# Attention with 16 heads of one batch per block, eight PSUM banks in new roles and one copy of q, k and v

### What is the reference?

```python
def _attn(x, ctx, Wq, Wk, Wv, Wo, bo):       # x: 16x128x128, ctx: x itself or 16x120x96
    q = (x @ Wq).reshape(b, n, HEADS, DHEAD)
    k = (ctx @ Wk).reshape(b, m, HEADS, DHEAD)
    v = (ctx @ Wv).reshape(b, m, HEADS, DHEAD)
    sim = jnp.einsum('bihd,bjhd->bhij', q, k) * scale
    attn = jax.nn.softmax(sim, axis=-1)
    out = jnp.einsum('bhij,bjhd->bihd', attn, v).reshape(b, n, INNER)
    return out @ Wo + bo
...
x = x + _attn(_ln(x), ...)                   # a feed-forward: x = x + gelu(_ln(x) @ w1 + b1) @ w2 + b2
```

### What was edited?

TensorE's program of a group becomes two halves, one for each batch. A half runs the transposes of two pairs, then the scores of two pairs, then the values of two pairs, so that all 16 heads of a batch go through one kind of matmul before the next; all eight chunks of q and k for the next group stand between the two halves, and v and the output projections stand behind the second. There are now four banks of scores and two pairs of banks for transposes; the first pair also holds the weighed values, the second also projections, y and transposed rows. q, k and v have one copy. ScalarE takes q and k chunks 5, 6 and 7 and VectorE 0 to 4 (before: 0, 3, 6 and the rest); the exponentials come four quads at a time. Ahead of the first group of an attention, four quads of scores are issued instead of six. In the thin stages the order of heads is changed so that an output copy covers 128 partitions and half of the columns. The group before a feed-forward and the gated feed-forward use the new banks in a matching order, and so does the start of an attention behind a feed-forward, whose chunks rotate over three banks.

The diff of the tiles and of GpSimd's program:

```diff
-        qkT = sb("qkT", [128, 2, CH, 2 * GN])
-        v_sb = sb("v_sb", [128, 2, GB, INNER])
+        qkT = sb("qkT", [128, CH, 2 * GN])
+        v_sb = sb("v_sb", [128, GB, INNER])
...
-        score_ps = [psum(f"score_ps{i}", [128, 4, 128]) for i in range(3)]
-        pT_both = psum("pT_both", [128, 2, 512])
-        pT_ps = [pT_both[:, i, :].rearrange("p (a b) -> p a b", a=4) for i in range(2)]
-        o_ps = psum("o_ps", [128, 512])
-        y_ps = psum("y_ps", [128, 512])
-        qk_ps = psum("qk_ps", [128, 512])
-
-        def score_bank(q):
-
-            return score_ps[0 if q % 2 == 0 else 1 + q // 2 % 2]
-
-        def qk_bank(c):
-
-            return (qk_ps, o_ps, y_ps, qk_ps, y_ps, o_ps, qk_ps, y_ps)[c]
+        score_ps = [psum(f"score_ps{i}", [128, 4, 128]) for i in range(4)]
+        pT_both = [psum(f"pT_both{pair}", [128, 2, 512]) for pair in range(2)]
+        av_ps = [pT_both[0][:, i, :] for i in range(2)]
+        free_ps = [pT_both[1][:, i, :] for i in range(2)]
+        y_ps, rows_ps = free_ps
+
+        def qk_bank(a, c):
+
+            if a.thin:
+                return (free_ps[0], free_ps[1], av_ps[0], flat(score_ps[0]))[c]
+            return (free_ps[0], free_ps[1], av_ps[0], av_ps[1], free_ps[0], free_ps[1],
+                    flat(score_ps[0]), flat(score_ps[1]))[c]
 
...
                 def group(g, par, last_pair, last, part=None):
                     Q = a.number * 64 + g * QUADS
                     b = nxt if last else a
-                    on = isinstance(b, Attention)
-                    normalise(Q + 6, 6, a.keys)
-                    normalise(Q + 7, 7, a.keys)
                     if part is not None and following is not None:
                         split_part(following, part, par)
-                    if on:
-                        normalise(Q + 8, 8, b.keys)
-                        normalise(Q + 9, 9, b.keys)
+                    for q in range(4, 8):
+                        normalise(Q + q, q, a.keys)
                     bias_ahead(a.stage, g, last_pair, nxt)
-                    if on:
-                        for q in range(10, 14):
```

More of the change, by code:

```diff
@@ L54, in __init__, with by_act, qk_count, qk_step @@
         self.counts = CH // self.chunks
[L56 to L66, removed]
+    def by_act(self, c, first=False):
+        return c in ((3,) if self.thin else (3, 5, 7) if first else (5, 6, 7))
+    def qk_count(self, c, first=False):
+        mine = [k for k in range(self.chunks) if self.by_act(k, first) == self.by_act(c, first)]
+        if c == mine[-1]:
+            return ACT_QK if self.by_act(c, first) else DVE_QK
+        return mine.index(c) + 1
+    def qk_step(self, c, first=False):
+        same = [k for k in range(c) if self.by_act(k, first) == self.by_act(c, first)]
+        return self.qk_count(c, first) - (self.qk_count(same[-1], first) if same else 0)
     def qk_by_act(self, g):
-        return (self.number * NG + g) * len(ACT_CHUNKS)
+        return (self.number * NG + g) * ACT_QK
     def qk_by_dve(self, g):
-        return (self.number * NG + g) * len(DVE_CHUNKS)
+        return (self.number * NG + g) * DVE_QK
     def head_of(self, quad, h):
@@ L77, in head_of, with value_of, out_cols @@
         return (h, self.space * j) if self.thin else (4 * (j // 2) + h, self.space * (j % 2))
-    def halves_of(self, quad):
-        return [self.head_of(quad + odd, h) for h in range(4) for odd in range(2)]
+    def value_of(self, quad, h):
+        pair, odd = quad % 4 // 2, quad % 2
+        return (2 * pair + h // 2, self.space * (2 * (h % 2) + odd)) if self.thin else (4 * pair + h, self.space * odd)
+    def out_cols(self, h):
+        block = h // 2 if self.thin else h
+        return slice(block * S, block * S + S)
 class FeedForward:
@@ L232, in first_qk_bank @@
         def first_qk_bank(c):
[L234 removed]
+            return (av_ps[0], av_ps[1], rows_ps)[c % 3]
         def hidden_bank(g, c):
[L239 to L244 removed]
@@ L444, in normalise_first @@
             def normalise_first(a):
-                for q in range(6):
+                for q in range(4):
                     normalise(a.number * 64 + q, q, a.keys)
@@ L559, in evacuate_pT, with qk @@
                 act.wait_ge(pT_in_psum, Q + 2)
+                both = pT_both[q // 2 % 2]
                 dst = pT[0:keys, q % 4:q % 4 + 2, :, :].rearrange("p q h (half s) -> p half (q h) s", half=2)
-                nc.scalar.activation(dst, pT_both[0:keys, :, :].rearrange("p half (n s) -> p half n s", s=64),
+                nc.scalar.activation(dst, both[0:keys, :, :].rearrange("p half (n s) -> p half n s", s=64),
                                      ACT.Copy).then_inc(pT_ready, 2)
             def first_group(a):
-                Q, n = a.number * 64, a.number * 32
+                Q = a.number * 64
+                def qk(c):
+                    if c < a.chunks:
+                        evacuate_qk(a, 0, c, first_qk_bank(c), True)
                 nc.scalar.activation(warm[:, :], half[:, 0:1], ACT.Exp)
-                evacuate_qk(a, 0, 0, 0, first_qk_bank(0))
-                evacuate_qk(a, 0, 0, 3, first_qk_bank(3))
+                qk(3)
                 exponentials(Q, 0, a.keys)
[L572 to L581, removed]
+                qk(5)
+                qk(7)
+                for q in range(1, 4):
+                    exponentials(Q + q, q, a.keys)
             def attention(a, nxt):
-                def group(g, par, last):
+                def group(g, last):
                     Q = a.number * 64 + g * QUADS
@@ L623, in attention @@
                 with act.Fori(0, NG // 2 - 1) as p:
[L624 to L627, removed]
+                    group(p * 2, False)
+                    group(p * 2 + 1, False)
+                group(NG - 2, False)
+                group(NG - 1, True)
             def take_biases(f):
@@ new lines, in group @@
+                    for q in range(8, 12):
+                        row_max(Q + q, q, b.keys)
+                    evacuate_out(a, n + 2, 2)
+                    evacuate_out(a, n + 3, 3)
+                    evacuate_v(b, v_after, 0, free_ps[0])
+                    inverse_sum(Q + 8, 8)
+                    if b.thin:
+                        evacuate_v(b, v_after + 2, 2, free_ps[1])
+                    else:
+                        evacuate_v(b, v_after + 1, 1, free_ps[1])
+                    inverse_sum(Q + 9, 9)
```

466 lines of the change are left out of this document (189 added, 277 removed).

### Where does the old version spend its time?

One profiled execution on the slowest core, in us unless ns is written; L12 is line 12 of the kernel. 1 busy time (PEld: TensorE's weight loads), 2 busy tenths in 40 slices (PEclk: granted clock), 3 DMA queues, 4 the chain that ended last, 5 costly groups with the idle time before them and its releaser, 6 DMA issues.

```text
span 2926.6 us, 97289 instructions
## 1 busy us (share of the span) xinstructions
PE 2816.0 (96%) x33408; PEld 2523.2 (86%) x33408; DVE 2052.4 (70%) x5244; ACT 2161.4 (74%) x8512; POOL 1331.7 (46%) x1480
## 2 busy tenths in 40 slices
PE   6999999999999999999999999999899999999998
PEld 5998887887888888889988888988789888898888
DVE  5777766676776777667777767777677777777775
ACT  4777767868967777667777577777577777677775
POOL 3444455535534444454444344444344443444332
PEclk9999999998999999999999999999999999999999
DMA  4000000001000000000000000000000000000000
GB/s 111 0 4 3 0 1 12 0 5 33 18 19 1 22 9 0 26 9 1 23 9 16 11 10 0 30 1 18 17 1 22 9 0 23 12 0 1 2 0 16
DMA packets 39469, 36.42 MB, mean 12 GB/s; under 512 B 13008, under 2 KB 33744, under 8 KB 39088
## 3 DMA queue, kind: packets, MB, share of 16 engines
q1 hardware_dynamic: 39216, 33.14, 4.3%
HBM read 32.09 MB, written 1.05 MB: 11 GB/s over the span
## 4 chain that ended last, share of the span: by engine, by line
PE 88%; DVE 5%; issue 3%; ACT 3%; DVEq 0%; DMA 0%; POOL 0%; SPq 0%; ACTq 0%
PE o_ps L1073 15%; PE score_ps L1048 15%; PE y_ps L1086 13%; PE pT_both L1062 9%; PE qk_ps L1017 6%; PE qk_ps L1019 5%; PE qk_ps L1018 5%; PE y_ps L1017 3%; PE o_ps L1017 2%; PE o_ps L1019 2%; PE o_ps L1018 2%; PE y_ps L1019 2%; PE y_ps L1018 2%; PE y_ps L1282 2%; ACT probs L552 2%
## 5 line engine op out<-in xcount | busy, mean ns | idle before, releaser
L435 POOL TENSOR_TENSOR probs<-probs,rinv 128x480 f32<-128x480 f32 (+1 forms) x896 | 901.0, 1014 | 1172.0 <-DVE rinv L785 1171.0
L552 ACT ACTIVATE probs<-score_ps,negmax 128x128 f32<-128x128 f32 (+1 forms) x3584 | 1248.2, 375 | 95.7 <-DVE negmax L780 95.7
L552 ACT ACTIVATION_READ_ACCUMULATOR probs<-score_ps,negmax 128x1 f32 x3584 | 787.8, 220 | 0.0
L780 DVE TENSOR_REDUCE negmax<-score_ps 128x4 f32<-128x480 f32 (+1 forms) x896 | 569.6, 668 | 192.0 <-PE score_ps L1048 189.3
L561 ACT ACTIVATE pT<-pT_both 128x1024 f32<-128x1024 f32 (+1 forms) x448 | 463.5, 1035 | 216.2 <-PE pT_both L1062 215.9
L1048 PE MATMUL score_ps<-qkT 64*128 64x120 f32 (+3 forms) x7168 | 504.5, 281 | 15.2 <-ACT probs L552 12.4
L1073 PE MATMUL o_ps<-pT,v_sb 120*64 120x128 f32 (+3 forms) x7168 | 491.2, 279 | 21.2 <-ACT pT L561 11.5
L1073 PEld LDWEIGHTS o_ps<-pT,v_sb 120*64 120x64 f32 (+3 forms) x7168 | 380.6, 133 | 104.2 <-issue 48.3
L1048 PEld LDWEIGHTS score_ps<-qkT 64*128 64x128 f32 (+1 forms) x7168 | 440.9, 189 | 25.7 <-ACT probs L552 9.8
L1086 PEld LDWEIGHTS y_ps<-wo_sb,outT 128*128 128x128 f32 x3328 | 405.3, 192 | 35.9 <-issue 15.9
L1086 PE MATMUL y_ps<-wo_sb,outT 128*128 128x128 f32 x3328 | 410.9, 276 | 11.2 <-issue 6.2
(11 more groups left out here) (139 smaller groups left out, 5059.7 us busy)
## 6 DMA issues: line engine op xcount, KB each, us to landing
w_raw<-L_xattn_w_qkv SPq DMA_DIRECT2D x12, 512.0 KB, 4.3
w_raw<-L_xattn_w_kv SPq DMA_DIRECT2D x8, 384.0 KB, 5.4
wo_sb<-L_xattn_w_sa_o SPq DMA_DIRECT2D x8, 256.0 KB
w_raw<-L_xattn_w_q SPq DMA_DIRECT2D x4, 512.0 KB, 3.9
wo_sb<-L_xattn_w_ca_o SPq DMA_DIRECT2D x8, 256.0 KB
obias<-out_biases SPq DMA_DIRECT2D x1, 1408.0 KB, 14.3
w_raw<-L_xattn_Wq SPq DMA_DIRECT2D x2, 512.0 KB, 4.6
wo_sb<-L_xattn_Wo SPq DMA_DIRECT2D x4, 256.0 KB
```

The lines of the kernel that those rows point to most:

```text
L435: nc.gpsimd.tensor_tensor(p, p, r, ALU.mult).then_inc(probs_ready, 1)
L552: e = nc.scalar.activation(probs[:, q % 4, h, 0:keys], score_bank(q)[:, h, 0:keys], ACT.Exp, bias=negmax[:, q % 4, h:h + 1], accum_out=sum ...
L780: nc.vector.tensor_reduce(negmax[:, q % 4, :], score_bank(q)[:, :, 0:keys], AX.X, ALU.max, negate=True).then_inc(negmax_ready, 1)
```

### What were the times without the change?

| what | value |
|---|---|
| time, median of 3 runs | 2925.57 us (2923.6 to 2931.3) |
| profiled execution: its own time / span | 2928.36 us / 2926.6 us |
| granted TensorE clock, mean | 0.992 |
| TensorE busy (matmul) | 2816.0 us, 96% |
| ScalarE busy | 2161.4 us, 74% |
| VectorE busy | 2052.4 us, 70% |
| GpSimd busy | 1331.7 us, 46% |
| TensorE's share of the chain that ended last | 88% |
| one self-attention group, 2202.62 to 2226.10 us | 23.48 us |
| busy in it: TensorE / ScalarE / VectorE / GpSimd | 23.48 / 18.25 / 16.48 / 12.04 us |
| mean of one normalisation of a quad (GpSimd) | 1014 ns |
| mean of one copy of a q and k chunk / of an output (VectorE) | 679 / 683 ns |

### Did it help?

Faster: a run takes 0.63% less time than it did.

The change takes 2912.59 us, median of 5 runs (2905.39 to 2912.66), against 2930.65 us of the kernel before, timed beside it: a ratio of 0.9937, 95% interval 0.9919 to 0.9955. It is faster by 0.6%, clear of the noise but within the 2% that count as "same" here; forecast were 2,850 us. The profiled execution after took 2905.39 us and the one before 2928.36, so the traces differ by 23 us where the medians differ by 18.

A forecast was written before the change was run, and what follows sets the result against it. TensorE was taken to bound the attention groups. From about 2,925 us, less 123 for fewer changes of matmul kind, plus 45 for waits and 5 for attention starts, came 2,852; it predicted 2,850 us, range 2,795 to 2,910.

The forecast's parts named there:

- The price of a change of kind: TensorE in a group: each round of values, transposes, scores costs 0.55 us beyond its work; two fewer rounds save 1.1 us.
- Waits in the full groups: TensorE waiting in each group for exponentials, reciprocal and normalisation before the second half's transposes: 0.4 us a group, 45 us.
- The start of an attention: Starts of eight attentions, with three banks: 2 us lost at each, less some 10 us from waits that vanish.
- 112 groups alike: The 1.1 us saved in one group, times 112 groups (14 attentions of 8), gives 123 us.
- eight projections of 0.72 us: TensorE's projections that, with 4 us of scores and values, cover 6 us of exponentials, a reciprocal and a 1.01 us normalisation.
- The way to be slower that it named: One copy of q, k, v stalls each half 0.9 us on ScalarE or VectorE: about 3,005 us; slower 0.10.

### Why was the prediction wrong?

It forecast 2,850 us (2,795 to 2,910), 75 us faster; the change measured 2912.59, 18 us faster than the kernel before. Its direction was right, its size was not: a quarter of the gain came.

**Main cause.** The full attentions gained 75.7 us, and the two thin attentions (heads 8 wide) with their feed-forwards gave 52.7 of it back. There a block of 16 heads goes round a loop: scores, values, first projection, VectorE's copy of that projection, reciprocal, four normalisations in a row of 4.04 us, transposes, scores. In the full group that was read TensorE waits for nothing: its projections cover the rest of the loop. In the thin stages it waited 53.5 us in 44 waits for the normalisations (2.4 us before the change), and with those waits the granted clock there fell from 0.99 and 0.96 to 0.82 and 0.80, which made the blocks in the loop longer still (a score block took 2.54 us where it takes 1.72 at full clock). Two remedies show the two parts: with the reciprocals ahead of the copies alone the kernel took 2887.03 us (26 less than the change), with unused matmuls in the waits alone 2881.08 us (31 less, clock 0.96), with both 2858.54 us (54 less), and the thin attentions were back at 152.8 and 152.3 us, from 173.7 and 171.3; before the change they took 148.6 and 149.7. Of the 52.7 us that the thin stages lost, the early reciprocals alone gave back 17.7, the unused matmuls alone 16.2 and both 40.0. The new banks and the single copy of q, k and v are the same in all of these, so they are not where most of the loss comes from.

**The price of a change of kind: right.** The prediction read 0.55 us for a round of values, transposes, scores and back to the projections, and 1.1 us for the two rounds of four that the change takes out of a group. A full self-attention group went from 23.48 to 22.46 us, 1.02 saved, with TensorE busy throughout. With scores and values put back in turns in the full attentions alone, the kernel took 2977.54 us, 65 more than the change (60 were expected), and that group 23.24 us: banks and copies were the same in both, so the gain is the changes of kind. The Trainium skill says it in "TensorEngine Tiling (Array Packing)", Key Properties: a change of tiling mode, not only of tile, drains TensorE. The trace agrees in that a change costs time (it does not show the drain itself): transposes followed by scores, both of 64 rows, took 0.04 us beyond their steps, scores followed by full matmuls 0.16.

**Waits in the full groups: too large.** The prediction set 0.4 us a group against the saving. The self-attention group of 22.46 us has none after the change.

**The start of an attention: too small.** It set 2 us each for eight. In the five full attentions that follow a feed-forward, the way from the feed-forward's second matmuls to the end of the first group's second output projection grew by 1.6 to 3.6 us (in the deep layers with the most, from 69.3 to 72.4 and from 69.0 to 72.5), although the group in it is 1.0 us shorter: about 2.6 to 4.6 us each. The two largest hold a pause of 1.5 and 1.7 us in the middle of the first transposes, for which the profile shows no cause.

**112 groups alike: wrong, and this is the step that failed.** The sum multiplied one full group's saving by all 112 groups and covered the round of exponentials, reciprocal and normalisation by "eight projections of 0.72 us". Sixteen of the groups are thin and have four such projections, so 2.9 us less to cover the round, half the v projections and half the output projection as well. For them the sum held a gain of about 0.7 us a group; they lost about 3 (53 / 16). That the full stages alone gained 75.7 us, as much as was forecast for the whole (75), is chance: by the sum's own terms they were worth about 62 (96 groups at 0.7, less 5 for the starts), and their waits came to nothing where 0.4 a group had been set.

**The way to be slower that it named was near, with another cause.** It was a stall in each half on ScalarE or VectorE, more than the saving, because q, k and v have one copy. A stall in each half did come, in 16 groups of 112, but through a late reciprocal on VectorE and GpSimd's run of four normalisations, which the prediction priced only for its last one; with the one copy kept, two remedies took most of it away. It put the first reciprocal nowhere: VectorE's order has it behind the copy of the first projection, 2.1 us after its exponentials ended (it started at 554.74 us in the trace, they ended at 552.60).

**The clock was not in the sum.** It was 0.992 over the span before, and 0.82 and 0.80 in the thin attentions after. The Trainium skill, "TensorE: Matmul & The Clock Gate", Part 1, says that the default state is throttled and that activity releases it. The trace agrees: work with unused results alone raised the clock in the thin attentions from 0.82 and 0.80 to 0.96, and the kernel took 31 us less, 16.2 of its profiled execution's 23.6 in the thin stages.

What stays open: the last 12.7 us of the thin stages (52.7 less 40.0); what made TensorE busy for 26 us longer there when transposes and scores by pairs were added to the early reciprocals (2896.71 us together, 2892.23 and 2887.03 alone); and whether eight buffers of probabilities would free the loop, since the run with them (3004.02 us) also put ScalarE's copies late.

### What carries over to other kernels?

A saving read from one stage holds for the stages that have the same work around it: before it is multiplied, look for stages where the same program has less work on the bounding engine, and ask there whether the round trip of one block through the other engines is still covered. When work is grouped into larger blocks, each engine's run of small steps becomes a run of four in series: list the first step of the next engine and what stands ahead of it in its in-order program. And where TensorE begins to wait, its clock can fall and add to the price of the wait; a run with unused matmuls in the waits tells the two apart, if it is read in the stages that it edits: here the whole kernel took 31 us less, the edited stages only 16.

### What had not been expected of the hardware

In the thin attentions the granted clock fell to 0.50 in stretches of 4 us, the lower of its two levels (1.2 of 2.4 GHz), although TensorE's longest wait for a normalisation there was 1.8 us and it was busy for 141 of the 174 us of the self attention. In the 8 us before one such stretch (538 to 542 us) it had been busy for 5.2 us; in the stretch itself it never paused. Before the change it was busy for 139 of 149 us and the clock stayed at 0.99. Unused matmuls in the waits raised it from 0.82 and 0.80 to 0.96, and those stages took 16 us less, with more work; six of the same kind behind a wait, on the loop, lengthened one turn by 2.1 us.
